# Weight preparation before the layers, and layernorm statistics taken at the end of the sub-layer before

## The diff under test

The preparation is emitted whole, ahead of the first sub-layer, and the first sub-layer is gated on all of it. Its W_in stores go by SyncE's queue, the scan has chunks of 1024 columns (512 before), the stages hold whole matrices in SBUF and store them in one DMA each, and the ternary tiles have rows of up to 4096 columns. The first conv mixer loads W_in four column blocks at a time, as the later one does. The statistics for an FFN are taken by the sub-layer ahead of it: after each tile's store the tile is loaded again and reduced. The ring for hiT_s has 4 slots.

```diff
-    def emit_prep_lite(wqload):
...
+    with nc.sbuf_tensor("wload", [128, 2 * H], F32) as wload, \
...
+         nc.sbuf_tensor("stage", [128, DC * H], BF16) as stage, \
...
         for part in range(3):
             for i in range(DC):
...
                 ldc = dma("gpsimd", wq_s, W_in[i * 128:(i + 1) * 128, part * D:(part + 1) * D], deps=dep)
-                stc = dma("gpsimd", win_s[i * 128:(i + 1) * 128, part * D:(part + 1) * D], wq_s, deps=[ldc])
+                stc = dma("sync", win_s[i * 128:(i + 1) * 128, part * D:(part + 1) * D], wq_s, deps=[ldc])
...
+        for i in range(EC3):
+            par = i % 2
+            wq_s = wqload2[:, par * D:(par + 1) * D]
+            dep = [q_guard[par]] if q_guard[par] else []
+            ld = dma("gpsimd", wq_s, W_qkv[i * 128:(i + 1) * 128, :], deps=dep)
+            lastq = transpose_blocks(
+                lambda bb, wq_s=wq_s: wq_s[:, bb * 128:(bb + 1) * 128], DC,
+                (lambda e, bb, pc, ps, i=i: e.copy(stage[:, bb * E3 + i * 128: bb * E3 + i * 128 + 128], ps[:, pc:pc + 128])),
+                [ld])
+            q_guard[par] = lastq
+        stq = dma("sync", wqkvT_s.rearrange("(dc p) e -> p dc e", p=128), stage[:, 0:DC * E3], deps=[lastq])
+        def wscale_pass(W_ap, ntiles, tilecols, ws_pp, wsi_pp, guard):
...
+            for k, src in enumerate(chunks):
+                par = k % 2
+                w_s = wscan[:, par * 1024:par * 1024 + 1024]
+                dep = [slot_guard[par]] if slot_guard[par] else []
+                ld = dma("sync", w_s, src, deps=dep)
+                rs = P.op("vector", lambda e, w_s=w_s: e.reduce_sum(colA[:, 0:1], w_s, AX, apply_absolute_value=True), deps=[ld, prev], fence=True)
+                slot_guard[par] = rs
+                prev = P.op("vector", lambda e: e.tensor_add(accv[:], accv[:], colA[:, 0:1]), deps=[rs], fence=True)
...
+        def tern_build(W_ap, wsi, wsi_done, ntiles, tilecols, nblk, col_of, buf_guard, stage_guard):
...
+                ld = dma("gpsimd", w_s, W_ap[i * 128:(i + 1) * 128, :], deps=gd)
+                a = P.op("vector", lambda e, tc=tilecols, w_s=w_s: e.tensor_scalar(tA[:, 0:tc], w_s, wsi[:, 0:1], 0.5, OP.mult, OP.is_gt), deps=[ld, t_prev, wsi_done])
+                b = P.op("vector", lambda e, tc=tilecols, w_s=w_s: e.tensor_scalar(tB[:, 0:tc], w_s, wsi[:, 0:1], -0.5, OP.mult, OP.is_lt), deps=[ld, t_prev, wsi_done])
+                ld_guard[par] = b
+                t = P.op("vector", lambda e, tc=tilecols, t_s=t_s: e.tensor_sub(t_s, tA[:, 0:tc], tB[:, 0:tc]), deps=[a, b, tern_guard[par]])
+                t_prev = t
+                last_ev = transpose_blocks(
...
+        e1 = tern_build(W1, ws1i_pp, ws1_done, H // 128, D, DC, lambda i, b: b * H + i * 128, None, [stq])
+        st1 = dma("sync", t1_s.rearrange("(dc p) h -> p dc h", p=128), stage[:, 0:DC * H], deps=[e1])
+        e2 = tern_build(W2, ws2i_pp, ws2_done, D // 128, H, HC, lambda i, b: b * D + i * 128, e1, [st1])
+        st2_ = dma("sync", t2_s.rearrange("(hc p) d -> p hc d", p=128), stage[:, 0:HC * D], deps=[e2])
+    prep_done = [st1, st2_, stq, bw1, bw2, wc_last, l_bin, l_sw, l_sb, l_iw, l_ib,
+                 l_bqk, l_bo, l_bv, l_id, l_ca, ws1_done, ws2_done]
...
+    def make_stats_prepass(src_ap):
+        st = {"pv": None, "b3": None}
+        def emit_tile(i, stv):
+            par = i % 2
+            o6 = par * 12
+            sl, ld = load_x_tile(ring_in, xring, i, src_ap, [stv], nogate=True)
+            xt = xring[:, sl * D:(sl + 1) * D]
+            a0 = P.op("vector", lambda e, xt=xt, o6=o6: e.bn_stats(st6[:, o6:o6 + 6], xt[:, 0:512]), deps=[ld, st["pv"]], fence=True, nogate=True)
+            a1 = P.op("vector", lambda e, xt=xt, o6=o6: e.bn_stats(st6[:, o6 + 6:o6 + 12], xt[:, 512:1024]), deps=[ld, a0], fence=True, nogate=True)
+            pv = P.op("vector", lambda e, i=i, o6=o6: e.bn_aggr(mvbuf[:, 2 * i:2 * i + 2], st6[:, o6:o6 + 12]), deps=[a0, a1], fence=True, nogate=True)
+            st["pv"] = pv
+            ring_in.use(sl, pv)
...
                 stv = dma("sync", dst_ap[i * 128:(i + 1) * 128, :], oring[:, so * D:(so + 1) * D], deps=evs)
                 ring_o.use(so, stv)
                 stores.append(stv)
-            if hk.get("flush"):
-                hk["flush"]()
+                if post_tile:
+                    post_tile(i, stv)
...
-             rsb("hiTb", [128, 3 * H], BF16) as hiTb:
+             rsb("hiTb", [128, 4 * H], BF16) as hiTb:
...
-            ringB = Ring(3)
+            ringB = Ring(4)
```

More of the change, by code:

```diff
@@ L378, in bias_bcast @@
         return last
-    WC = [None, None]
-    def emit_prep_lite(wqload):
+    with nc.sbuf_tensor("wload", [128, 2 * H], F32) as wload, \
+         nc.sbuf_tensor("tA", [128, H], BF16) as tA, \
+         nc.sbuf_tensor("tB", [128, H], BF16) as tB, \
+         nc.sbuf_tensor("tern", [128, 2 * H], BF16) as tern, \
+         nc.sbuf_tensor("accv", [128, 1], F32) as accv, \
+         nc.sbuf_tensor("stage", [128, DC * H], BF16) as stage, \
+         nc.sbuf_tensor("wscan", [128, 2 * 1024], F32) as wscan, \
+         nc.sbuf_tensor("wqload", [128, 2 * D], BF16) as wqload:
+        wc_prev = [None, None]
+        wc_last = None
         for part in range(3):
@@ L395, in build_nc @@
[L395 to L518, removed]
-            if a2:
-                t12.append(a2.pop(0))
-        L2 = ([mk_tail(st_s1, accv, ws1_pp, ws1i_pp, "ws1i", H * D),
-               mk_tail(st_s2, accv2, ws2_pp, ws2i_pp, "ws2i", H * D),
-               mk_bw("bw1", "ws1i", b1w_row, b1_row, l_b1r),
-               mk_bw("bw2", "ws2i", b2w_row, b2_row, l_b2r)] + t12)
-        L3 = []
-        return {"L1": L1, "L2": L2, "L3": L3}
@@ L529, in ln_transpose_all @@
-    def ln_transpose_all(src_ap, start_deps, xlnT, tile_deps=None, hook=None):
+                stc = dma("sync", win_s[i * 128:(i + 1) * 128, part * D:(part + 1) * D], wq_s, deps=[ldc])
+                wc_prev[par] = stc
+                wc_last = stc
+        lastq = None
+        wqload2 = stage[:, DC * E3:DC * E3 + 2 * D]
+        q_guard = [None, None]
+        for i in range(EC3):
[8 more added lines that the diff above has]
+            q_guard[par] = lastq
@@ new lines, in build_nc @@
+        stq = dma("sync", wqkvT_s.rearrange("(dc p) e -> p dc e", p=128), stage[:, 0:DC * E3], deps=[lastq])
+        def wscale_pass(W_ap, ntiles, tilecols, ws_pp, wsi_pp, guard):
+            z = P.op("vector", lambda e: e.memset(accv[:], 0.0), deps=[guard] if guard else [])
+            prev = z
+            slot_guard = [guard, guard]
+            W_v = W_ap.rearrange("(a p) d -> p a d", p=128)
+            chunks = []
+            if tilecols >= 1024:
+                for a in range(ntiles):
+                    for d0 in range(0, tilecols, 1024):
+                        chunks.append(W_v[:, a:a + 1, d0:d0 + 1024])
+            else:
+                ga = 1024 // tilecols
+                for a0 in range(0, ntiles, ga):
+                    chunks.append(W_v[:, a0:a0 + ga, :])
+            for k, src in enumerate(chunks):
[6 more added lines that the diff above has]
+                prev = P.op("vector", lambda e: e.tensor_add(accv[:], accv[:], colA[:, 0:1]), deps=[rs], fence=True)
+            dep0 = [prev, o_ones_f] + ([LP["psK"]] if LP["psK"] else [])
+            m = P.op("tensor", lambda e: e.matmul(psK[0:1, 0:1], ones_col_f[:, 0:1], accv[:, 0:1], start=True, stop=True), deps=dep0)
+            sc = P.op("vector", (lambda e, n=ntiles * 128 * tilecols: e.tensor_scalar(colA[0:1, 0:1], psK[0:1, 0:1], 1.0 / n, EPS_Q, OP.mult, OP.max)), deps=[m], fence=True)
+            LP["psK"] = sc
+            m2 = P.op("tensor", lambda e: e.matmul(psK[:, 0:1], ones_row_f[0:1, :], colA[0:1, 0:1], start=True, stop=True), deps=[sc, LP["psK"]])
+            c1 = P.op("vector", lambda e: e.tensor_copy(ws_pp[:], psK[:, 0:1]), deps=[m2], fence=True)
+            LP["psK"] = c1
+            return P.op("vector", lambda e: e.reciprocal(wsi_pp[:], ws_pp[:]), deps=[c1], fence=True)
@@ new lines, in build_nc @@
+        ws1_done = wscale_pass(W1, H // 128, D, ws1_pp, ws1i_pp, None)
+        ws2_done = wscale_pass(W2, D // 128, H, ws2_pp, ws2i_pp, ws1_done)
+        bw1 = P.op("vector", lambda e: e.tensor_scalar_mul(b1w_row[:], b1_row[:], ws1i_pp[0:1, 0:1]), deps=[ws1_done, l_b1r])
+        bw2 = P.op("vector", lambda e: e.tensor_scalar_mul(b2w_row[:], b2_row[:], ws2i_pp[0:1, 0:1]), deps=[ws2_done, l_b2r])
+        def tern_build(W_ap, wsi, wsi_done, ntiles, tilecols, nblk, col_of, buf_guard, stage_guard):
+            last_ev = None
+            ld_guard = [buf_guard, buf_guard]
+            tern_guard = [buf_guard, buf_guard]
+            sg = stage_guard
+            t_prev = None
+            for i in range(ntiles):
+                par = i % 2
+                w_s = wload[:, par * H:par * H + tilecols]
+                t_s = tern[:, par * H:par * H + tilecols]
+                gd = [ld_guard[par]] if ld_guard[par] else []
```

(123 more changed lines are left out.)

51 lines of the change are left out of this document (14 added, 37 removed).

## The computation

```python
x = x + conv_mixer(LN(x))      # u@W_in + b_in; causal depthwise conv (3 taps); q,k,v;
                               # v = conv4(k*v); (q*v)@W_out + b_out
x = x + bitlinear_ffn(LN(x))
x = x + causal_attention(LN(x))  # qkv = x@W_qkv.T + b_qkv, one head of 1024
x = x + bitlinear_ffn(LN(x))     # the same weights again

def bitlinear(x, W, b):
    w_scale = clip(mean(abs(W)), 1e-5)                 # one number for the whole matrix
    Wq = clip(round(W / w_scale), -1, 1) * w_scale     # ternary weights
    x_scale = clip(max(abs(x), axis=-1), 1e-5)
    xq = clip(round(x * 127 / x_scale), -128, 127) * x_scale / 127
    return xq @ Wq.T + b
# bitlinear_ffn(x) = bitlinear(gelu(bitlinear(x, W1, b1)), W2, b2); W1 4096x1024, W2 1024x4096
```

## Baseline

| | |
|---|---|
| median of 2 runs | 8365.61 us (8359.94 to 8371.27) |
| the profiled execution's time, and the span of its slowest core | 8318.51 us, 8317.0 us |
| spans of the eight cores | 8216.2 to 8317.0 us |
| PE busy / VectorE busy / ScalarE busy | 4390.6 (53%) / 2108.0 (25%) / 1928.9 (23%) us |
| shares of the chain that ended last | PE 44%, DMA 24%, ACT 11%, DVE 9%, issue 7%, SPq 3% |
| PE busy in 0 to 200, 200 to 400, 1200 to 1400 us | 8.10, 29.34, 42.55 us |
| same three stretches, mean busy share of the DMA engines | 0.50, 0.50, 0.31 |
| q0 (issued by GpSimd), q1 (issued by SyncE) | 79.71 MB, 545.56 MB |

### Its profile

One profiled execution on the slowest core, in us unless ns is written; L12 is line 12 of the kernel. 1 busy time (PEld: TensorE's weight loads), 2 busy tenths in 40 slices (PEclk: granted clock), 3 DMA queues, 4 the chain that ended last, 5 costly groups with the idle time before them and its releaser, 6 DMA issues.

```text
span 8317.0 us, 64189 instructions; the slowest of 8 cores (8216.2 to 8317.0 us)
## 1 busy us (share of the span) xinstructions
PE 4390.6 (53%) x21256; PEld 1890.1 (23%) x21256; DVE 2108.0 (25%) x2951; ACT 1928.9 (23%) x3336; POOL 156.6 (2%) x232
## 2 busy tenths in 40 slices
PE   0155422124554659635555668455556586355567
PEld 0121111101222223312222233122222233122222
DVE  0311122224442011234440020244410111344400
ACT  0223210102332022223330045033310212233300
POOL 1100001100000000000000000000000000000000
PEclk9988755557777879767777879677777787677787
DMA  4532333341012221220113232500122211211122
GB/s 100 122 84 70 80 96 89 90 134 54 31 38 84 91 95 35 71 99 32 37 36 114 91 105 93 174 31 31 38 96 81 90 42 59 99 38 39 56 102 78
DMA packets 435785, 629.40 MB, mean 76 GB/s; under 512 B 196738, under 2 KB 297218, under 8 KB 427267
## 3 DMA queue, kind: packets, MB, share of 16 engines
q1 hardware_dynamic: 408228, 545.56, 20.3%
q0 software_dynamic: 27232, 79.71, 4.2%
HBM read 478.37 MB, written 163.58 MB: 77 GB/s over the span
## 4 chain that ended last, share of the span: by engine, by line
PE 44%; DMA 24%; ACT 11%; DVE 9%; issue 7%; SPq 3%; POOL 0%; ACTq 0%; DVEq 0%; POOLq 0%
PE psA L812 7%; PE psC L922 7%; PE psB L812 6%; PE psD L922 6%; DMA hiTb<-hiT_s 5%; DMA xring<-xscr_a 5%; DMA winb<-win_s 4%; DMA wtern<-W 4%; ACT hB L844 3%; SPq L255 3%; ACT hstage L878 2%; PE psT L300 2%; PE psA L966 1%; PE psB L966 1%; DMA p_wqload<-W_in 1%
## 5 line engine op out<-in xcount | busy, mean ns | idle before, releaser
L922 PE MATMUL psC<-t2b,hiTb 128*128 128x512 bf16 x2048 | 580.1, 453 | 622.5 <-DMA hiTb<-hiT_s 622.5
L300 PE MATMUL psT<-identt,xib 128*128 128x128 bf16 x256 | 37.4, 301 | 1381.1 <-DVE xib L796 1381.1
L812 PE MATMUL psA<-t1b,xiT 128*128 128x512 bf16 x2048 | 594.9, 443 | 57.6 <-ACT xiT L799 57.4
L831 DVE TENSOR_REDUCE colA<-hB 128x1 f32<-128x4096 f32 x64 | 282.9, 4420 | 1043.0 <-ACT hB L819 1043.0
L812 PE MATMUL psB<-t1b,xiT 128*128 128x512 bf16 x2048 | 522.3, 401 | 0.0
L922 PE MATMUL psD<-t2b,hiTb 128*128 128x512 bf16 x2048 | 470.8, 390 | 0.0
L922 PEld LDWEIGHTS psC<-t2b,hiTb 128*128 128x128 bf16 x2048 | 225.7, 112 | 963.6 <-issue 822.9
L614 PE MATMUL psA<-xlnTa,winb 128*128 128x512 bf16 (+1 forms) x960 | 236.1, 395 | 267.7 <-SPq L605 240.5
L930 DVE SCALAR_TENSOR_TENSOR oring<-psC,ws_pp,xring 128x512 f32<-128x512 f32 x64 | 48.0, 750 | 1216.0 <-PE psC L926 1216.0
L300 PEld LDWEIGHTS psT<-identt,xib 128*128 128x128 bf16 x256 | 22.2, 126 | 1391.8 <-issue 1391.8
L300 PE MATMUL psT<-identt,ternb 128*128 128x128 bf16 x256 | 35.3, 287 | 563.4 <-DVE ternb L487 563.4
(11 more groups left out here) (185 smaller groups left out, 6335.6 us busy)
## 6 DMA issues: line engine op xcount, KB each, us to landing
xring<-xscr_a SPq DMA_DIRECT2D x192, 512.0 KB, 3.8
hiT_s<-hstage SPq DMA_DIRECT2D x512, 128.0 KB, 1.9
hiTb<-hiT_s SPq DMA_DIRECT2D x64, 1024.0 KB, 6.1
xring<-x_in SPq DMA_DIRECT2D x64, 512.0 KB, 4.2
p_wscan<-W SPq DMA_DIRECT2D x128, 256.0 KB, 3.2
wtern<-W POOLq DMA_DIRECT2D x64, 512.0 KB, 4.7
xscr_a<-oring SPq DMA_DIRECT2D x64, 512.0 KB, 2.9
t1b<-t_s SPq DMA_DIRECT2D x16, 2048.0 KB, 17.8
```

Of the source, the lines that this page charges most:

```text
L300: (lambda e, b=b, j=j, ps=ps: e.matmul(ps[:, (b - j) * 128:(b - j + 1) * 128], src_fn(b), identt[:], start=True, stop=True)),
L812: P.op("tensor", (lambda e, dcc=dcc, hc2=hc2, ps=ps: e.matmul(ps[:, 0:512], xiT[:, dcc * 128:(dcc + 1) * 128], t1b[:, dcc * H + hc2 * 512: ...
L831: h1 = P.op("vector", lambda e, pA=pA, hs=hs: e.reduce_max(pA, hs, AX, apply_absolute_value=True), deps=gel, fence=True)
L922: P.op("tensor", (lambda e, hcc=hcc, eh=eh, ps=ps, slh=slh: e.matmul(ps[:, 0:512], hiTb[:, slh * H + hcc * 128: slh * H + (hcc + 1) * 128] ...
```

## On the chip

Run time went down by 7.4%.

| | before | after |
|---|---|---|
| median | 8309.85 us (8261.88 to 8371.27, 10 runs) | 7693.94 us (7656.4 to 7803.59, 11 runs) |
| profiled execution, span of the slowest core | 8317.0 us (core 1) | 7682.0 us (core 5) |
| mean granted TensorE clock, by core | 0.764 to 0.772 | 0.806 to 0.809 |

The ratio is 0.9256 (95% interval 0.922 to 0.9291): the kernel is 7.4% faster. The median of before comes from more runs here than the 8365.61 us that the prediction started from. In some executions of either kernel the four cores of one die show a lower granted clock and take over 1% longer; the ratios leave these out, so they differ a little from the quotients of the medians.

A forecast was written before the change was run, and what follows sets the result against it. It took the kernel to wait on DMA where the change acts, with the interleaved preparation setting the first sub-layer's pace. Sum: 8366 - 570 (preparation) - 160 (feed-forward starts) + 230 (prepass charge) = 7866 us, say 7860, range 7740 to 7990.

The forecast's parts named there:

- The direction: Whole kernel: faster by over 2% at a chance of 0.96, within 2% 0.03, slower 0.01.
- the first step: First sub-layer: the interleaved preparation sets the pace, ternary tiles one behind the other at about 11.4 us, costing about 1290 us.
- the size of the serial preparation: Preparation up front: W_in 115, W_qkv 125, scan 170, ternary W1 115, W2 92, stores plus start 100, about 720 us.
- The scan's pace: Preparation scan: 2.65 us a tile as in the statistics pass, so 170 us for 64 chunks.
- The gain of this term: Preparation moved up front: about 1290 us becomes about 720 us, a gain of 570 us.
- Changes nothing: Fourth slot for hiTb: no effect, since its load stands in the queue behind the previous tile's store.
- about 40 us from each of four starts of an FFN: Feed-forward starts: the statistics prepass removes about 40 us from each of four, 160 us.
- Together +230: Statistics prepass: its charge to two sub-layers' output projections and to attention, 230 us in all.
- The shares: Prepass charge: 75 us for each of two sub-layers' output projections, 40 us each in attention.
- The starting time: Whole kernel before the change: 8366 us in the forecast sum.

## Review

### Why the prediction was partly right

**The main cause of the faster kernel** is the preparation of the weights: woven into the first conv mixer it added 1296 us (1828 us against 532 for the same mixer without it, core 1), ahead of it it takes 636 us. With the preparation up front and no statistics prepass the kernel took 7672.9 us, ratio 0.9219, so the whole gain is there. The old preparation was slow mostly because queues of DMA issues stopped, and not because an engine or the memory was full (mean DMA share 0.37). GpSimd issued the store of each ternary tile, which waits for ScalarE, ahead of the next load, so that a tile took 10.8 us although two slots were there. With the stores alone moved to SyncE the kernel took 7979.45 us, ratio 0.9643. A no-operation made SyncE wait for every block of W_in to land; with it alone removed the kernel took 8095.09 us, ratio 0.9752. Both together gave 0.9494 and shortened the first phase from 1828 to 1365 us, 463 us. Interleaving by itself cost little: with both stops gone, the same pieces ahead of the mixer took the phase from 1365 to 1321 us. The large tiles and whole-matrix stores of the change took it to 1153 us; which of them counts was not isolated.

The Trainium skill, "DMA: Bandwidth & Descriptors", section "Anatomy of one DMA — SWDGE (gpsimd) path", says that a semaphore wait of a DMA happens on the issuing sequencer before dispatch, and not in the DMA engines. The trace agrees: GpSimd stood 9.4 to 9.8 us on the store's wait while a free slot waited for the load behind it. The same page of the Trainium skill, section "Issuing engines are not separate DMA queues", says that starting DMAs from several engines saves only the time the sequencer takes to initiate them. The measurement differs: the issue itself takes 0.91 us for a store, and with the pieces ahead of the mixer moving it took a tile from 10.8 to 5.4 us, because the wait moved with it.

**The direction and the first step held**: that the interleaved preparation sets the pace of the first phase, with the ternary tiles one behind the other, and costs about 1290 us there (measured 1296). Why the tiles stood one behind the other, the stopped queue, was not in the prediction.

**The step that failed is the size of the serial preparation**, "about 720 us in all". It took 636. By stages, core 1 of the kernel after against the estimate: W_in and start 104 us (115 and about 10 for the start), W_qkv 87 (125), scan 198 (170), ternary W1 101 (115), and 140 from the end of W1 (496) to the end (92 and two exposed stores of about 90). W_qkv and the second half were over-sized: loads of W_qkv in two slots landed in about 3.6 us (4.8 before), and the loads and the VectorE part of W2 ran under the store of t1 (its first two tiles were ready before the store had landed), which the estimate had added one behind the other. The scan's pace was nearly right, 2.8 us a chunk against the 2.65 taken from the statistics pass; but its first chunk, issued right after the 6 MB store of W_qkv, took 22 us to land. The gain of this term was 660 us on core 1 (1296 - 636) and 654 on core 5, instead of 570.

**"Changes nothing": the fourth slot of hiTb.** This held. TensorE of core 1 waited 622.5 us for that load before and 615.2 us after, 9.6 us at each of 64 tiles on average, since the load stands in SyncE's queue behind the previous tile's store. Core 1 after:

```profile
2042.67 0.32 SPq L255 DMA_DIRECT2D xscr_b<-oring  x1
2043.08 0.38 SPq L255 DMA_DIRECT2D hiTb<-hiT_s  x1
2049.55 8.56 PE L881 MATMUL psC<-t2b,hiTb 128*128 128x512 bf16 x32 [7.86 <-DMA hiTb<-hiT_s]
```

It is the pattern of the ternary tiles once more, a load behind a store that waits for compute, and 615 us of it are left. No run moved it.

**The prepass was to remove about 40 us from each of four starts of an FFN**: it removed 39 to 50 us each, 183 in all on core 1 and 175 on core 5, instead of 160.

**"Together +230" for what the prepass gives back was too little**: core 5 gives back 280 (60 and 62 in the mixers, 80 and 78 in attention), and core 1 gives back 258 with the prepass against the same kernel without it (61, 56, 71 and 70). Core 1 of the kernel before gives 217, but its second sequence ran at a lower granted clock. The shares were off too: 75 had been forecast for each mixer, 40 for each attention. The output tile of the mixer went from 6.1 to 10.2 us, against 10.8 forecast. In attention VectorE's masks and maxima wait behind the reload too: it stood 6.87 us for the reload before it could mask the next scores. So the prepass moved a pass that was cheap where it stood (about 45 us) to a place where each tile makes a round trip through memory on the path, and the kernel is 62 us (core 1 of the profiles) to 75 us (medians of the core spans at the higher clock) slower for it.

**The starting time was too high as well**: 8365.61 us came from two executions, ten give 8309.85, and the core spans with a granted clock of 0.773 or more have a median of 8221. The forecast gain was 500 us (570 + 160 - 230). Core 5 gained 534, and its terms account for it: 84 more for the preparation and 15 more for the starts, less 50 for the larger give-back and 15 for the FFN second halves. Core 1 gained 670, and 59 of its 136 us above core 5 are in the FFN second halves, which had the same instructions. Of the 172 us between the forecast 7866 and the measured 7694, 56 are the start against the median of ten and 34 the sum of these terms; the other 82, by which the medians gained more than core 5, were not taken apart; that the granted clock can make as much is seen on core 1. The preparation is the largest term that was off, and the too small give-back hid part of it.

### What to carry to other kernels

A slot more is worth nothing while a queue of DMA issues stands on a wait: before counting buffers, read what the issuing engine does between two loads. If it stands on a store of the same loop, or on a no-operation that waits for a landing, issue the two from different engines or in another order. Work hidden in another stage has to be priced by what it makes that stage longer, here 1296 us against 636 ahead of it; but look for stops first, since two of them made 463 us of the difference and the place of the work 44. A pass moved to where its data is produced gains nothing if it waits for a store to land and for a reload in the same queues.

### What the runs showed of the hardware

The granted clock of one and the same stage differs from run to run and from core to core, between the two levels (1.0 is 2.4 GHz, 0.5 is 1.2 GHz). In the run without the prepass, core 1, the mixer right behind the preparation had a mean of 0.94: 375.6 us busy for 1896 matmuls, 518 us long. The second sequence's mixer in the run with the old pieces up front and stores on SyncE had 0.76: 426.8 us busy for the same 1896 matmuls, 566 us long. The first mixer of that same run took 536 us at 0.93. The mean alone doesn't tell the cost: the second mixer of the run without the prepass had 0.86 and was busy for 375.1 us, 520 us long, hardly different from the one at 0.94: the mean is over the whole stretch, with the time in which TensorE stands idle. Differences of 30 to 50 us a stage from the clock are as large as the effects of the prepass, so a stage's difference is read beside its TensorE busy time.
